# A two-layer graph attention kernel: TensorE's loop over the units of the second layer written out, ScalarE's copies of V one group later

## The chip, the core and the metric

The kernel runs on one core of one Trainium2 chip. The metric is the device time in microseconds; "before" is the median of three runs. The engines are TensorE (PE in the profile; PEld is its loading of weights), VectorE (DVE), ScalarE (ACT), GpSimd (POOL) and SyncE (SP), which here issues most of the DMAs.

## What is computed

Two graph attention layers with layernorm in front and a residual around each, for 4096 nodes with 128 features and a 4096 x 4096 adjacency matrix. The change touches the second layer, which has four heads of 32 features:

```python
h = (x @ W).reshape(N, H, D)
si, sj = einsum('nhd,d->nh', h, a1), einsum('nhd,d->nh', h, a2)
e = si[:, :, None] + sj.T[None, :, :]
e = where(e > 0, e, 0.2 * e)
e = where(adj[:, None, :] > 0, e, -9e15)
out = einsum('nhm,mhd->nhd', softmax(e, axis=-1), h).reshape(N, H * D)
return gamma * (out - mean(out)) * rsqrt(var(out) + eps) + beta
```

## The kernel before

The first layer and the load of the adjacency matrix take the time up to about 250 us. The adjacency then lies in SBUF as a byte mask, and the second layer works from that.

exp(leaky_relu(si + sj)) is a product of a factor of si and one of sj, with one pair of factors where the sum is positive and another where it is not. So each head needs two masked sums over the nodes: over the neighbours with si + sj > 0 (the *positive* pass, `pos`, k = 0) and over the others (the *negative* pass, k = 1). The masks are made as bytes and read by TensorE as fp8 weights; the moving matrix is V, the head's features times the factor of sj, split into three bf16 parts (high, middle, low) of 33 columns each, 99 columns in all.

**Units and groups.** The work is cut into 8 units, u = 0 to 7: head h = u // 2 and half c = u % 2 of the rows (16 row tiles). A unit has 8 groups g of 4 column tiles. For each group there is one of four slots in SBUF (g % 4), and

- ScalarE writes the signs of si + sj for three of the group's four column tiles (`sign`, line 400), once the slot is free, that is, once the negative pass four groups back is done (`group_done`);
- VectorE writes the fourth (`sign`, line 867), then `mask_pass` (line 967) makes the positive mask in place, TensorE's `positive(u, g)` sums over it, and after that VectorE's `negative_pass` (line 974) turns the slot into the rest mask for TensorE's `negative(u, g)`;
- TensorE's `sweep` (line 639) is 16 x 4 = 64 matmuls for either. Each is a weight load and a matmul, two instructions. The positive sums lie in PSUM banks 0 to 3, the negative ones in banks 4 to 7.

TensorE's order is positive(u, 0), negative(u - 1, 7), positive(u, 1), negative(u, 0), positive(u, 2), ... Unit 0 is written out; units 1 to 7 are one loop on the engine, `pe.Fori(1, UNITS)`, whose body is a unit of 1024 matmuls and whose semaphore waits are worked out from the loop's register. It waits for `masks` before a positive piece, for `v_ready` before an even group, for `negs` before a negative piece, and in group 0 for `reduced`, bank by bank.

VectorE's order in a unit, for each g: in g = 0 `reduce_banks` of the last unit's positive banks (line 928, four instructions); mask(g); early hooks (g = 1: `reduce_banks` of the negative banks, which waits for `group_done`; g = 2 to 6: the steps of `combine`, lines 944 to 957); sign(g + 1); negative pass(g - 1); late hooks, which are the steps of V for the next head.

**V for the next head** is made in four batches b of 8 column tiles, spread over the odd unit (h, 1) and the even unit (h + 1, 0) after it. For a batch VectorE computes `v_weighted` (line 907), ScalarE copies it to the high part (`v_high`, line 471), VectorE takes `v_remainder` (line 912), ScalarE copies that to the middle part (`v_middle`, line 475), and VectorE writes the low part (`v_low`, line 916), which sets `v_ready`. VectorE's places are (group, step, batch): in the odd unit (3, weighted, 0), (5, remainder, 0), (5, weighted, 1), (7, low, 0), (7, remainder, 1), (7, weighted, 2); in the even unit (1, low, 1), (1, remainder, 2), (1, weighted, 3), (3, low, 2), (3, remainder, 3), (5, low, 3). They stand after the mask, sign and negative pass of their group. ScalarE's places stand *before* its signs of the group.

VectorE and ScalarE run the units in loops of their own, one pass for an odd and an even unit. SyncE loads the row of si for each unit into one of two buffers (`load_si`, 1 MB, broadcast to all partitions) as soon as all masks of the unit that used the buffer before are made. All three engines are coupled by semaphores alone.

Of the kernel before, what the change touches and what calls it, by code (L numbers as in the profile page):

```python
# [16 lines left out]
H = 4  # L17
# [17 lines left out]
HALVES = 2  # L35
HT = T // HALVES
CH = HT * P
UNITS = H * HALVES
# [29 lines left out]
def build(nc, x, adj, w_fc, w_fc_t, b_fc, w_att, w1, w1_t, a, gamma, beta, eye, si_rows, x1_dram, out):  # L68
    with ExitStack() as ctx:
# [133 lines left out]

        def head_of(u):

            return u // HALVES if isinstance(u, int) else (u // HALVES).with_bounds(max_val=H - 1)

        def tile_of(tensor, t):

# [121 lines left out]
        def _(act):  # L331
# [64 lines left out]
            def sign(h, c, g, j):  # L396

                t = g * GT + j
                bias = sj[:, t, h:h + 1] if isinstance(h, int) else sj[:, t, ds(h, 1)]
                act.activation(slots[g % SLOTS][:, :, j, :].bitcast(I8), sib[c].rearrange("p (t i) -> p t i", t=HT),  # L400
                               ACT.Sign, bias=bias).then_inc(signs, 1)
# [75 lines left out]
            def unit(h, c, hooks, done=()):  # L477

                u = h * HALVES + c
                act.wait_ge(sib_in[c], h * 16 + 16)  # L480
                for g in range(GROUPS):
                    for hook in hooks.get(g, ()):
                        hook()
                    if not (isinstance(u, int) and u == 0 and g < SLOTS):
                        act.wait_ge(group_done, u * GROUPS + (g - SLOTS + 1))
                        act.nop(nofuse=True)
                    for j in range(GT - 1):
                        if (g, j) not in done:
                            sign(h, c, g, j)

            def v_hooks(h, at):

                hooks = {}
                for g, f, b in at:
                    hooks.setdefault(g, []).append(lambda f=f, b=b: f(h, b))
                return hooks
# [23 lines left out]
            for s in range(2):  # L520
                act.wait_ge(x1_out[s], 16 * (T // 2))
            with act.Fori(0, H - 1) as h:
                unit(h, 1, v_hooks(h + 1, [(5, v_high, 0), (7, v_middle, 0), (7, v_high, 1)]))
                unit(h + 1, 0, v_hooks(h + 1, [(1, v_middle, 1), (1, v_high, 2), (3, v_middle, 2), (3, v_high, 3), (5, v_middle, 3)]))
            unit(H - 1, 1, {})
            for f in range(4):
                final_sqrt(f)
# [8 lines left out]
        def _(pe):  # L536
# [109 lines left out]
            def positive(u, g):  # L646

                pe.wait_ge(masks, u * GROUPS + (g + 1))
                if g % 2 == 0:
                    pe.wait_ge(v_ready, head_of(u) * VBATCHES + (g // 2 + 1))  # L650
                pe.nop(nofuse=True)
                sweep(u, g, 0, pos_done)

            def negative(u, g):

                pe.wait_ge(negs, u * GROUPS + (g + 1))
                pe.nop(nofuse=True)
                sweep(u, g, 1, group_done)

            def unit(u):  # L660

                for g in range(GROUPS):
                    positive(u, g)
                    if g:
                        negative(u, g - 1)
                    elif not (isinstance(u, int) and u == 0):
                        negative(u - 1, GROUPS - 1)

            def mean_of_h():
# [8 lines left out]
            for g in range(1, GROUPS):  # L678
                positive(0, g)
                negative(0, g - 1)  # L680
            with pe.Fori(1, UNITS) as u:
                unit(u)
            negative(UNITS - 1, GROUPS - 1)

# [431 lines left out]
```

## Time and profile before

| | |
|---|---|
| median of 3 runs | 733.41 us (732.73 to 734.83) |
| the profiled execution | 731.02 us, of which the span from first to last instruction is 729.1 us |
| TensorE busy | 595.5 us (82%) |
| VectorE busy | 604.9 us (83%) |
| ScalarE busy | 518.2 us (71%) |
| matmuls of the second layer (line 639) | 8192, 258.7 to 693.2 us, idle before them 58.0 us |
| load of a unit's si rows, 1 MB, issue to landing | 9.1 us (median of 8) |
| mean granted TensorE clock | 0.945 of full speed |

Busy means that an instruction of the engine was running. In a row of the view in order of time, the first number is the start and the second the length in us; the number in brackets is how long the engine was idle just before, and what released it. "issue" means that the engine waited for nothing that the profile shows. Which engine released a wait is inferred by the profile: it names the last one by its time.

### The profile page before, as it was taken

The page shows a single profiled execution, that of the slowest core. Times are in us where ns is not written, and L with a number is a line of the kernel's source. Part 1 is how long each engine was busy: PE and PEld are TensorE (multiplying, and loading weights), DVE is VectorE, ACT ScalarE, POOL GpSimd, SP SyncE. Part 2 cuts the span into 40 slices and gives each one's busy share as a digit, 9 for nine tenths or more (in the row PEclk, how much of TensorE's full clock was granted, in tenths as well). Part 3 has the DMA queues.
Part 4 walks back from the last instruction along what each step waited for, and adds up shares of the span by engine and source line. Part 5 has one row for each costly group of instructions (what it writes and reads, how often), then busy time and mean ns, then how long its engine had stood idle before and what let it go on. Part 6 is the DMA issues. An engine that isn't in the chain of part 4 may idle for free.

```text
span 729.1 us, 22998 instructions
## 1 busy us (share of the span) xinstructions
PE 595.5 (82%) x9440; PEld 509.4 (70%) x9440; DVE 604.9 (83%) x1058; ACT 518.2 (71%) x502; POOL 52.5 (7%) x107
## 2 busy tenths in 40 slices
PE   2878999999999279989689699689879879979900
PEld 2634556556655179989689699689879878979900
DVE  6899788787776578899979969979959979979965
ACT  3564354444444599998969968969968969989513
POOL 0002222222232100000000000000000000000000
PEclk9999999999999679999999989999989999999965
DMA  8964999998995210200200300200300200100032
GB/s 279 403 268 176 371 317 327 340 341 304 355 339 162 48 35 4 60 3 3 62 3 3 60 4 3 60 4 3 55 8 4 47 16 3 31 4 3 4 115 87
DMA packets 44123, 85.88 MB, mean 118 GB/s; under 512 B 3456, under 2 KB 25088, under 8 KB 44032
## 3 DMA queue, kind: packets, MB, share of 16 engines
q1 hardware_dynamic: 38704, 82.13, 33.9%
q10 hardware_dynamic: 5328, 2.36, 1.1%
q8 instruction: 79, 1.29, 0.8%
q14 instruction: 12, 0.10, 0.0%
HBM read 80.22 MB, written 4.26 MB: 116 GB/s over the span
## 4 chain that ended last, share of the span: by engine, by line
DVE 25%; ACT 21%; DMA 20%; PE 16%; issue 14%; DVEq 2%; ACTq 1%; SPq 0%
ACT arena L400 19%; DMA arena<-in_adj 15%; PE ps L639 13%; DVE arena L867 4%; DVE mask L695 3%; DVE arena L967 3%; DVE arena L928 2%; DVE arena L974 2%; DMA arena<-si_rows 1%; DVE mask L700 1%; DMA mask<-in_b_fc 1%; PE ps L586 1%; DVE arena L907 1%; DVE arena L944 1%; DMA out_rows<-late 1%
## 5 line engine op out<-in xcount | busy, mean ns | idle before, releaser
L639 PE MATMUL ps<-arena 128*128 128x99 bf16 x8192 | 384.5, 210 | 58.0 <-issue 27.8
L639 PEld LDWEIGHTS ps<-arena 128*128 128x128 fp8e4 x8192 | 378.6, 99 | 64.0 <-issue 62.5
L400 ACT ACTIVATE arena<-arena,sj 128x2048 int8<-128x2048 f32 x192 | 366.2, 1988 | 17.2 <-PE ps L639 15.4
L586 PE MATMUL ps<-arena 128*128 128x388 bf16 x1024 | 178.7, 327 | 5.5 <-DVE arena L789 5.5
L967 DVE SCALAR_TENSOR_TENSOR arena<-arena,mask 128x2048 uint32<-128x2048 uint32 x64 | 146.4, 2288 | 22.7 <-ACT arena L400 22.7
L586 PEld LDWEIGHTS ps<-arena 128*128 128x128 fp8e4 x1024 | 100.0, 98 | 68.6 <-issue 6.2
L695 DVE TENSOR_SCALAR mask<-arena 128x1024 int32 (+1 forms) x108 | 76.7, 712 | 18.3 <-DMA arena<-in_adj 15.7
L867 DVE TENSOR_SCALAR arena<-arena 128x2048 int8<-128x2048 f32 x64 | 81.4, 1272 | 0.1
L974 DVE TENSOR_SCALAR arena<-arena 128x2048 uint32<-128x2048 uint32 x64 | 78.2, 1222 | 0.1
L351 ACT ACTIVATE arena<-mask 128x2048 int16 (+1 forms) x32 | 61.1, 1909 | 9.7 <-PE ps L586 3.6
L415 ACT ACTIVATE mv<-mv,eps 128x1 f32<-128x1 f32 x31 | 9.1, 295 | 74.9 <-DVE mv L817 74.9
L928 DVE TENSOR_REDUCE arena<-ps 128x132 f32<-128x396 f32 x64 | 33.9, 566 | 31.3 <-PE ps L639 28.2
L304 POOL TENSOR_TENSOR arena<-arena,beta_b 128x128 f32<-128x128 f32 x32 | 24.4, 762 | 180.6 <-DVE mv L817 168.2
L475 ACT ACTIVATE arena<-arena 128x528 bf16<-128x528 f32 x16 | 10.2, 653 | 23.6 <-DVE arena L912 23.6
L801 DVE TENSOR_REDUCE arena<-ps 128x129 f32<-128x387 f32 x32 | 17.7, 554 | 5.3 <-PE ps L586 5.3
L316 POOL TENSOR_TENSOR h_sum<-h_sum,hfeat 128x132 f32<-128x132 f32 x32 | 18.2, 568 | 11.6 <-ACT hfeat L434 8.3
L597 PE MATMUL ps<-consts,arena 128*128 128x128 f32 x32 | 9.9, 309 | 10.2 <-DVE arena L822 10.2
L500 ACT ACTIVATE std<-agg,eps 128x4 f32<-128x4 f32 x8 | 2.4, 294 | 21.4 <-DVE agg L1025 21.3
L597 PEld LDWEIGHTS ps<-consts,arena 128*128 128x128 f32 x32 | 4.5, 140 | 18.0 <-DVE arena L822 17.1
L813 DVE SCALAR_TENSOR_TENSOR arena<-arena,mv,hfeat 128x128 f32<-128x128 f32 x32 | 11.4, 357 | 6.0 <-issue 5.1
L432 ACT ACTIVATE late<-ps 128x4 f32 (+1 forms) x32 | 5.6, 175 | 14.7 <-PE ps L601 8.3
L601 PE MATMUL ps<-arena 128*128 128x136 f32 x64 | 13.1, 287 | 3.5 <-ACT arena L422 3.5
(110 smaller groups left out, 351.8 us busy)
## 6 DMA issues: line engine op xcount, KB each, us to landing
arena<-in_adj SPq DMA_DIRECT2D x108, 512.0 KB, 5.1
mask<-in_adj SPq DMA_DIRECT2D x5, 2048.0 KB, 23.2
arena<-si_rows SPq DMA_DIRECT2D x8, 1024.0 KB, 9.1
hfeat<-in_x SPq DMA_DIRECT2D x4, 512.0 KB, 6.3
x_rows<-arena ACTq DMA_DIRECT2D x32, 64.0 KB, 4.4
late<-x_rows SPq DMA_DIRECT2D x6, 256.0 KB, 3.0
out_rows<-late SPq DMA_DIRECT2D x6, 256.0 KB, 3.3
arena<-x_rows SPq DMA_DIRECT2D x2, 256.0 KB, 4.4
```

The costliest lines, as they stand in the source:

```text
L304: pool.tensor_tensor(x1_beta[:, s], x1[:, s], beta_b[:, :], ALU.add).then_inc(x1_plus, 1)
L316: pool.tensor_tensor(h_sum[:, :], h_sum[:, :], src, ALU.add).then_inc(h_summed, 1)
L351: act.activation(ring[:, s].rearrange("p b c -> p (b c)").bitcast(I16), src.bitcast(I16), ACT.Copy).then_inc(in_ring, 1)
L400: act.activation(slots[g % SLOTS][:, :, j, :].bitcast(I8), sib[c].rearrange("p (t i) -> p t i", t=HT), ACT.Sign, bias=bias).then_inc(signs, 1)
L586: ins = pe.matmul(acc[s][:, 0:G_COLS], ring[:, s, j].bitcast(FP8), G[:, j, :], start=(j == 0), stop=(j == T - 1))
L639: ins = pe.matmul(ps[:, BANKS * k + b, at:at + 3 * HW], slots[g % SLOTS][:, i, j, :].bitcast(FP8), V[:, g * GT + j, k, :], start=(g == 0 a ...
L695: dve.tensor_scalar(dst.bitcast(I8), stage[:, q, :], 0.0, float(EDGE), ALU.is_gt, ALU.mult).then_inc(compared, 1)
L801: dve.tensor_reduce(num, acc[s][:, 0:3 * W0].rearrange("p (k c) -> p c k", k=3), X_AXIS, ALU.add)
L867: dve.tensor_scalar(slots[g % SLOTS][:, :, GT - 1, :].bitcast(I8), sib[c].rearrange("p (t i) -> p t i", t=HT), bias, -1.0, ALU.is_lt, ALU. ...
L928: dve.tensor_reduce(R[:, k, b * BANK_TILES:(b + 1) * BANK_TILES], ps[:, BANKS * k + b, 0:BANK_TILES * 3 * HW].rearrange("p (t k c) -> p t ...
L967: dve.scalar_tensor_tensor(z, z, SIGN_FLIP, m, ALU.bitwise_xor, ALU.bitwise_and).then_inc(masks, 1)
L974: dve.tensor_scalar(z, z, SIGN_BITS, 1, ALU.bitwise_and, ALU.logical_shift_right).then_inc(negs, 1)
```

## The change

TensorE's loop over units 1 to 7 is written out, with plain numbers in its waits; what it issues and in which order is the same. ScalarE's copies for V stand one group later: the high part of batch 0 before the signs of group 6 of the odd unit instead of 5, and so on; the middle part of batch 0 and the high part of batch 1 move from group 7 of the odd unit to group 0 of the even one, where they come behind ScalarE's wait for the unit's si rows (`sib_in`). VectorE's order is as before.

```diff
--- before.py
+++ after.py
@@ -203,7 +203,7 @@
 
         def head_of(u):
 
-            return u // HALVES if isinstance(u, int) else (u // HALVES).with_bounds(max_val=H - 1)
+            return u // HALVES
 
         def tile_of(tensor, t):
 
@@ -520,8 +520,9 @@
             for s in range(2):
                 act.wait_ge(x1_out[s], 16 * (T // 2))
             with act.Fori(0, H - 1) as h:
-                unit(h, 1, v_hooks(h + 1, [(5, v_high, 0), (7, v_middle, 0), (7, v_high, 1)]))
-                unit(h + 1, 0, v_hooks(h + 1, [(1, v_middle, 1), (1, v_high, 2), (3, v_middle, 2), (3, v_high, 3), (5, v_middle, 3)]))
+                unit(h, 1, v_hooks(h + 1, [(6, v_high, 0)]))
+                unit(h + 1, 0, v_hooks(h + 1, [(0, v_middle, 0), (0, v_high, 1), (2, v_middle, 1), (2, v_high, 2),
+                                               (4, v_middle, 2), (4, v_high, 3), (6, v_middle, 3)]))
             unit(H - 1, 1, {})
             for f in range(4):
                 final_sqrt(f)
@@ -663,7 +664,7 @@
                     positive(u, g)
                     if g:
                         negative(u, g - 1)
-                    elif not (isinstance(u, int) and u == 0):
+                    else:
                         negative(u - 1, GROUPS - 1)
 
             def mean_of_h():
@@ -678,7 +679,7 @@
             for g in range(1, GROUPS):
                 positive(0, g)
                 negative(0, g - 1)
-            with pe.Fori(1, UNITS) as u:
+            for u in range(1, UNITS):
                 unit(u)
             negative(UNITS - 1, GROUPS - 1)
```

## Rows read from the trace of the kernel before

**Rows 1.** Waits, 307 to 643 us: engine, line, releaser; total us, times, longest.

```profile
PE ps L639 <- issue: 27.2, 6, 6.4
PE ps L639 <- DVE arena L967: 15.7, 17, 5.7
PE ps L639 <- DVE arena L974: 4.1, 9, 0.5
...
DVE arena L928 <- PE ps L639: 24.8, 6, 6.9
...
ACT arena L475 <- DVE arena L912: 23.6, 12, 6.8
ACT arena L400 <- PE ps L639: 12.6, 5, 5.8
```

**Rows 2.** TensorE in order of time: start us, us, what; idle before and releaser.

```profile
264.38 5.86 PE L639 MATMUL ps<-arena 128*128 128x99 bf16 x128 [0.61 <-issue]
...
283.61 22.98 PE L639 MATMUL ps<-arena 128*128 128x99 bf16 x512 [0.79 <-DVE arena L967]
307.44 2.38 PE L639 MATMUL ps<-arena 128*128 128x99 bf16 x50 [0.86 <-DVE arena L967]
311.46 6.48 PE L639 MATMUL ps<-arena 128*128 128x99 bf16 x142 [1.64 <-issue]
318.39 26.12 PE L639 MATMUL ps<-arena 128*128 128x99 bf16 x576 [0.45 <-DVE arena L974]
345.10 5.86 PE L639 MATMUL ps<-arena 128*128 128x99 bf16 x128 [0.58 <-DVE arena L967]
...
362.38 10.14 PE L639 MATMUL ps<-arena 128*128 128x99 bf16 x192 [5.03 <-issue]
...
376.98 3.00 PE L639 MATMUL ps<-arena 128*128 128x99 bf16 x64 [0.99 <-DVE arena L967]
380.46 8.89 PE L639 MATMUL ps<-arena 128*128 128x99 bf16 x192 [0.48 <-DVE arena L974]
389.86 5.95 PE L639 MATMUL ps<-arena 128*128 128x99 bf16 x128 [0.51 <-DVE arena L967]
...
419.46 10.59 PE L639 MATMUL ps<-arena 128*128 128x99 bf16 x192 [5.72 <-DVE arena L967]
```

**Rows 3.** VectorE in order of time, around the ends of units 1 and 2.

```profile
349.05 2.29 DVE L967 SCALAR_TENSOR_TENSOR arena<-arena,mask 128x2048 uint32<-128x2048 uint32 x1 [1.26 <-ACT arena L400]
351.26 1.28 DVE L867 TENSOR_SCALAR arena<-arena 128x2048 int8<-128x2048 f32 x1
352.46 1.22 DVE L974 TENSOR_SCALAR arena<-arena 128x2048 uint32<-128x2048 uint32 x1
...
355.51 2.00 DVE L928 TENSOR_REDUCE arena<-ps 128x132 f32<-128x396 f32 x4
357.43 2.29 DVE L967 SCALAR_TENSOR_TENSOR arena<-arena,mask 128x2048 uint32<-128x2048 uint32 x1
...
411.62 2.28 DVE L967 SCALAR_TENSOR_TENSOR arena<-arena,mask 128x2048 uint32<-128x2048 uint32 x1
```

**Rows 4.** One us of unit 2: TensorE busy (matmuls), granted clock, DMA share, GB/s.

```profile
363.40:364.40 1.00, 1.00 (x15) 0.50 0.00 0
```

**Rows 5.** ScalarE in order of time, its longest wait in unit 2.

```profile
373.89 0.66 ACT L475 ACTIVATE arena<-arena 128x528 bf16<-128x528 f32 x1 [6.25 <-DVE arena L912]
```

**Rows 6.** Busy us by engine (PE, PEld, DVE, ACT, POOL), units 2 and 3.

```profile
362.30:419.40 57.10, 48.48 (x1024) 47.49 (x1024) 50.41 (x48) 49.95 (x29) 0.00 (x0) 0.95 0.11 21
419.40:474.30 54.90, 48.43 (x1024) 47.74 (x1024) 46.34 (x49) 46.25 (x29) 0.00 (x0) 0.96 0.09 22
```

**Rows 7.** DMA from 390 to 406 us: queue, packets, MB, share; q8 carries instructions.

```profile
q8 instruction: 3, 0.05, 1.3%
```

**Rows 8.** DMA from 298.5 to 309.0 us: the only queue with packets.

```profile
q1 hardware_dynamic: 1980, 1.01, 37.7%
```

**Rows 9.** DMA from 309.0 to 312.0 us: the instruction queue.

```profile
q8 instruction: 1, 0.02, 1.9%
```

## The prediction

> **What bounds the kernel now.** I looked at the busy shares by slices first. The first layer (to about 250 us) is untouched by the change, the tail after TensorE's last matmul (693 us) too; so only the second layer between them matters. There no engine is the bound by itself. Between 307 and 643 us lie the units 1 to 6 of the PE loop, and the view of waits [rows 1] shows three engines that take turns waiting. TensorE is idle for 27.2 + 15.7 + 4.1 = 47.0 us, VectorE's reduces wait 24.8 us for TensorE, and ScalarE waits 23.6 us before its middle parts of V and 12.6 us for free slots.
>
> Then I read TensorE in order of time [rows 2]. A unit is 1024 matmuls in 16 pieces of 64; 192 matmuls without a stop take 8.89 us, so a piece is 2.93 us and a unit at least 46.9 us. The starts of units 1 and 3 are 419.46 - 307.44 = 112.0 us apart, two units, so 9 us of each unit is lost. Four kinds of loss can be told apart.
>
> (a) Where one pass of the loop ends and the next begins, TensorE stands still: 5.03 us before unit 2, 5.72 us before unit 3. The view gives the second to VectorE's mask, but the mask of unit 3, group 0 is the one from 411.62 to 413.9 us [rows 3]; it was there when TensorE stopped at 413.7. For unit 2 the mask ended at 359.72 [rows 3], and TensorE began 2.66 us later, where it else begins 0.45 us behind VectorE. The "issue" row has 27.2 us in 6 times [rows 1]; one of them is the 1.64 us of (b), so five back edges take 25.6 us, and with the 5.72 all six take 31.3 us.
>
> (b) In the first pass TensorE stops for 1.64 us after 50 matmuls [rows 2], with no branch taken there.
>
> (c) After a back edge the first matmuls run at half clock: the granted clock is 0.50, 1.2 GHz, after 5 us of standing still, where it was 1.00 before [rows 4]. The 192 matmuls from 362.38 took 10.14 us and those from 419.46 took 10.59, against 8.89: 1.25 and 1.70 us. After the shorter stop of 1.64 us there is no such loss. Six boundaries at an estimated 1.35 us make 8 us.
>
> (d) Within a unit are true waits for VectorE: 0.45 us in each unit behind the negative pass of group 0, and in an even unit 0.99 and 0.48 more [rows 2], because VectorE makes V there. The others, 0.58 before the mask piece at 345.10 and 0.51 at 389.86, come from ScalarE: VectorE had itself waited for signs. An odd unit has two of that kind (about 1.1 us), an even one two (about 0.95).
>
> Together: 47.0, less the 0.86 us at 307.44 that stays, plus 0.45 in unit 7, plus 8 of clock: 54.6 us lost between 307.44 us and TensorE's end.
>
> **The change, TensorE's loop written out.** It removes seven passes' bookkeeping and six taken branches; it adds no engine work. What ends the stop at a boundary is then VectorE's chain. Durations from [rows 3], from start to start: sign 1.20, negative pass and V's three steps (low, remainder, weighted) 3.05, four reduces 1.92, mask 2.29 to its end, then 0.45 us to TensorE.
>
> After an odd unit the chain from the end of mask 7 is 1.20 + 3.05 + 1.92 + 2.29 + 0.45 = 8.9 us. In unit 1 mask 7 ends at 351.3, 43.9 us after TensorE's start [rows 2, 3]; on the way VectorE waits for (b), 1.64, and twice for ScalarE's signs, 1.26 before mask 7 [rows 3] and as much before mask 5, 2.5 together. Without these it is 39.8 us, and the next unit can start 39.8 + 8.9 = 48.7 us after this one. TensorE itself needs 46.9 + 0.45 = 47.35, so the stop is 1.3 us. In units 3 and 5 the 1.35 us of the clock stand where the 1.64 stood; I take 1.7 us. After an even unit there is no V work; the last bank of the positive pass must be reduced (0.6), then mask and delay (2.7), less the 2.93 us piece that TensorE still has: 0.4 at least. VectorE may come to it a little late, as the 0.86 us into unit 1 shows [rows 2]; I take 0.7. Sum: 1.3 + 2 x 1.7 + 3 x 0.7 = 6.8 us in place of 31.3. None is much longer than the 1.64 us that left the clock alone, so (c) goes too.
>
> VectorE's waits for the second bank set (24.8 us) go with it: they begin when TensorE's second piece of the unit runs, and that comes 2 to 6 us earlier.
>
> **ScalarE's copies one group later.** The copies stay 8 a pair of units, 0.6 us each; nothing is added. They move behind three more sign instructions. In the kernel before, ScalarE, which may be four groups ahead, stops at the middle part of batch 2 for VectorE's remainder, 6.25 us at 373.89 [rows 5], and at the others for 0.3 to 2.3 us. One group later most of what it asks for is done. VectorE's order stays: it needs the middle part of batch 0 after mask 7. That mask needs the signs of group 7, and ScalarE copies right after them, 0.6 us or 1.2 us with the high part, while VectorE still has mask, sign and negative pass (4.5 us). So no wait is made there, nor in the even unit, where the same holds at groups 1, 3 and 5. If that cover were gone it would be 0.6 us a place. The copy before group 0 now stands behind ScalarE's wait for the next si rows; they are requested a unit earlier and land 9.1 us after their issue, so that costs nothing. TensorE's wait for V batch b comes with a mask that VectorE makes after it. What goes are the ScalarE waits in (d), 3 x 1.1 + 3 x 0.95 = 6.2 us.
>
> What remains within units is 4 x 0.45 for the odd and last, and 3 x (0.45 + 0.99 + 0.48): 7.6 us.
>
> **What the others allow.** In units 2 and 3 together VectorE was busy for 50.41 + 46.34 = 96.8 us and ScalarE for 49.95 + 46.25 = 96.2 us [rows 6]. TensorE's pair comes out at 93.8 + 0.45 + 1.92 + 1.7 + 0.7 = 98.6 us. It fits, by 2 us only.
>
> **The sum.** 54.6 - 6.8 - 7.6 = 40.2 us. That assumes instructions always in time. The trace says how they come: one 16 KB packet for 128 matmuls, three in the 16 us from 390 [rows 7]. But from 298.5 to 309.0 us not one came, while the si rows (1.01 MB) were loading [rows 8]; the next started just as that load ended [rows 9], and TensorE stood still from 309.8 to 311.5. So (b) can be a fetch held up by the load, not the loop's head, and such a load lies across each of the boundaries into units 1 to 6. The bounds are 0 and 6 x 1.64 = 9.8 us. I take 3.1, as two such stops: the other loads I see held a packet up less. Forecast: 40.2 - 3.1 = 37 us. The profiled execution took 731.02 us (span 729.1), so 694.0; the median is 2.4 above it, and I predict 696.4.
>
> The Trainium skill (Runtime: NRT & Kernel Launch, section Instruction fetch mechanics) says that sequential fetch is mostly hidden while a taken branch outside the two pages at hand stalls. This trace agrees on the branch, with (a), but its 1.64 us speaks against fully hidden; by the page alone the sum would be 40.2.
>
> **Rivals.**
> *R1, the fetch is hidden throughout.* The whole 40 us come: 693.3. For it: unit 0 is written out already, and 512 of its matmuls ran in 22.98 us on end [rows 2]. Against: the gap in the packets. With a slightly quicker boundary down to 690. Chance 0.22.
> *R2, each si load stops TensorE.* Six stops of 1.64 us, and most of it passes on, as VectorE waits for the banks of just those pieces: 40.2 - 9.8 = 30 us, 703. Chance 0.13.
> *R3, the new order of the copies gains nothing*, since ScalarE meets its waits one group later: the 6.2 us of (d) stay, 40.2 - 3.1 - 6.2, about 31 us, 702.5; with ScalarE just 2 us off the bound, some more, to 706. Chance 0.14.
> *R4, the stops are not the branch's* but a page fetch that comes with every 1024 matmuls; then only the copies help, at most 6 us: 728 to 733. Against: units 0 and 7 cross pages without a stop. Chance 0.04.
> *R5, slower:* written out, TensorE waits at each of 8 x 7 = 56 pages instead of at six edges. From 40.2/56 = 0.72 us a page it decides against the change; at 1 us it would be 16 us slower, 749. In unit 0 the only pause put down to issue is 0.61 us over seven pages [rows 2], so 0.1 a page. Chance 0.03.
> The forecast itself, 694 to 700, has 0.44.
>
> **The numbers.** 696.4. Low 689: R1 with all three engines near 97 us a pair. High 709: R2 and R3 together (40.2 - 9.8 - 6.2 = 24 us). Outside it I leave R4, R5 and some of both ends. A measurement tells 0.3% (2.2 us) from no change. Faster 0.94, within 0.3% 0.03, slower 0.03.
>
> **What would show it.** TensorE's stops at the six boundaries 0.4 to 2 us, none of 3.5 to 6.4; clock 1.00 through the units; a pair of units at 98 to 101 us in place of 112; VectorE's wait of its reduces for TensorE near nothing; ScalarE's wait before the middle parts from 23.6 to under 8 us, in part turned into waits for slots. Packets of instructions later than 6 us after the one before, with a TensorE stop behind them, would be R2. Waits of mask on signs of over 1 us in odd units would be R3. The prediction fails if stops over 3 us stay at the boundaries, or new ones stand at every page.

## The result

The changed kernel takes 689.47 us (median of 4 runs, 688.38 to 690.85) against 733.07 us of the kernel before on the same chip: ratio 0.9415, 95% interval 0.9377 to 0.9453. That is 43.6 us less, where 37 us were forecast (696.4 us); the time lies inside the range by 0.5 us. Six more runs in a later set gave 0.9404 (0.9365 to 0.9443).

The page of the changed kernel, span and busy times with their shares:

```profile
span 687.6 us, 22846 instructions
...
PE 584.0 (85%) x9440; PEld 499.6 (73%) x9440; DVE 603.2 (88%) x1058; ACT 515.8 (75%) x502; POOL 53.4 (8%) x107
```

VectorE's and ScalarE's busy times hardly moved (604.9 to 603.2 and 518.2 to 515.8 us). TensorE's fell by 11.5 us, most of it the half clock that is gone, and the span by 41.5 us. The waits from 307 to 643 us, as in [rows 1]:

```profile
PE ps L640 <- DVE arena L968: 9.6, 10, 1.8
PE ps L640 <- DVE arena L975: 4.2, 10, 0.6
PE ps L640 <- issue: 3.3, 2, 2.1
...
DVE arena L929 <- PE ps L640: 2.3, 2, 1.8
...
ACT arena L400 <- PE ps L640: 5.7, 7, 2.4
```

TensorE's idle time of 47.0 us has become 17.1 us, and the row "issue" went from 27.2 to 3.3. VectorE's wait for the second bank set went from 24.8 to 2.3 us. ScalarE's 23.6 us before the middle parts have no row any more; in their place are 5.7 us for free slots, less than the 12.6 of before. TensorE in order of time, units 1 to 4, against [rows 2]:

```profile
309.50 2.56 PE L640 MATMUL ps<-arena 128*128 128x99 bf16 x54 [0.61 <-DVE arena L968]
313.30 6.32 PE L640 MATMUL ps<-arena 128*128 128x99 bf16 x138 [1.25 <-issue]
319.97 37.25 PE L640 MATMUL ps<-arena 128*128 128x99 bf16 x832 [0.36 <-DVE arena L975]
359.03 8.70 PE L640 MATMUL ps<-arena 128*128 128x99 bf16 x192 [1.81 <-DVE arena L968]
368.08 3.02 PE L640 MATMUL ps<-arena 128*128 128x99 bf16 x64 [0.35 <-DVE arena L975]
372.09 3.00 PE L640 MATMUL ps<-arena 128*128 128x99 bf16 x64 [0.99 <-DVE arena L968]
375.67 31.75 PE L640 MATMUL ps<-arena 128*128 128x99 bf16 x704 [0.57 <-DVE arena L975]
407.62 1.53 PE L640 MATMUL ps<-arena 128*128 128x99 bf16 x31 [0.20 <-DVE arena L968]
411.25 7.40 PE L640 MATMUL ps<-arena 128*128 128x99 bf16 x161 [2.10 <-issue]
419.01 37.25 PE L640 MATMUL ps<-arena 128*128 128x99 bf16 x832 [0.35 <-DVE arena L975]
458.06 8.70 PE L640 MATMUL ps<-arena 128*128 128x99 bf16 x192 [1.80 <-DVE arena L968]
```

The boundaries stop TensorE for 1.81 us (into unit 2), 0.20 (unit 3), 1.80 (unit 4); units 5 to 7 repeat 0.20, 1.80, 0.20. A run of 832 matmuls, 13 pieces, has no stop in it, where there were three runs of 576, 128 and 128. Two stops are left with no engine behind them: 1.25 us in unit 1 and 2.10 us in unit 3, both inside the first piece. The clock, in the column after the engines' busy times (PE, PEld, DVE, ACT, POOL), for units 2 to 5:

```profile
359.03:554.75 195.72, 185.04 (x4096) 183.18 (x4097) 192.37 (x193) 191.02 (x113) 0.00 (x0) 1.00 0.11 24
```

It is 1.00 all through, where one us of unit 2 had 0.50 [rows 4]. VectorE is busy for 192.37 of 195.72 us, 98.3%, and ScalarE for 97.6%.

One measure is used below for all kernels, *the loop's part*: from TensorE's start of unit 1 to its last matmul. Before it was 693.2 - 307.4 = 385.7 us [rows 2], after it is 652.5 - 309.5 = 343.0 us: 42.7 us less. The layers before and the tail differ by a us or two from run to run, whatever the kernel, and this measure leaves them out. It is read from one trace of each kernel, and the traced execution of the kernel before was 2.4 us under the median; so the run times stand beside it. In the changed kernel it came out at 343.0 us in two traces (E5).

### The profile page after: what moved, and what is told of

The parts are those of the page before. It is cut to its first block, busy times and chain, and to the rows that moved or that the text cites. A ratio compares the mean times of both kernels' runs of the same rounds, so it can differ in the third digit from the quotient of the medians.

```text
span 687.6 us, 22846 instructions
## 1 busy us (share of the span) xinstructions
PE 584.0 (85%) x9440; PEld 499.6 (73%) x9440; DVE 603.2 (88%) x1058; ACT 515.8 (75%) x502; POOL 53.4 (8%) x107
## 4 chain that ended last, share of the span: by engine, by line
DVE 32%; PE 23%; DMA 20%; issue 13%; ACT 8%; DVEq 3%; ACTq 0%; SPq 0%
PE ps L640 20%; DMA arena<-in_adj 15%; ACT arena L400 6%; DVE arena L868 6%; DVE arena L968 5%; DVE mask L696 4%; DVE arena L975 2%; DVE arena L945 1%; DVE arena L929 1%; DMA mask<-in_b_fc 1%; DMA arena<-si_rows 1%; DVE mask L701 1%; PE ps L587 1%; DVE arena L908 1%; DMA out_rows<-late 1%
## 5 line engine op out<-in xcount | busy, mean ns | idle before, releaser
L640 PE MATMUL ps<-arena 128*128 128x99 bf16 x8192 | 372.4, 208 | 27.1 <-DVE arena L968 19.4
L640 PEld LDWEIGHTS ps<-arena 128*128 128x128 fp8e4 x8192 | 368.7, 97 | 30.9 <-issue 30.5
L587 PEld LDWEIGHTS ps<-arena 128*128 128x128 fp8e4 x1024 | 100.0, 98 | 68.6 <-issue 6.3
L696 DVE TENSOR_SCALAR mask<-arena 128x1024 int32 (+1 forms) x108 | 76.9, 714 | 19.3 <-DMA arena<-in_adj 16.6
L598 PE MATMUL ps<-consts,arena 128*128 128x128 f32 x32 | 9.9, 310 | 11.6 <-DVE arena L823 11.4
L602 PEld LDWEIGHTS ps<-arena 128*128 128x128 f32 x64 | 11.6, 196 | 6.1 <-ACT arena L422 4.1
```

What stands on the lines that cost most here:

```text
L587: ins = pe.matmul(acc[s][:, 0:G_COLS], ring[:, s, j].bitcast(FP8), G[:, j, :], start=(j == 0), stop=(j == T - 1))
L602: pe.matmul(psF[s][:, 0:D + 2 * H], hT[:, s], w1_aug, start=True, stop=True).then_inc(feat_ps, 1)
L640: ins = pe.matmul(ps[:, BANKS * k + b, at:at + 3 * HW], slots[g % SLOTS][:, i, j, :].bitcast(FP8), V[:, g * GT + j, k, :], start=(g == 0 a ...
L696: dve.tensor_scalar(dst.bitcast(I8), stage[:, q, :], 0.0, float(EDGE), ALU.is_gt, ALU.mult).then_inc(compared, 1)
```

## The experiments

### E1 to E4: the parts, fewer edges, no loads

E1 is the change without its second part:

```diff
-                unit(h, 1, v_hooks(h + 1, [(6, v_high, 0)]))
-                unit(h + 1, 0, v_hooks(h + 1, [(0, v_middle, 0), (0, v_high, 1), (2, v_middle, 1), ...]))
+                unit(h, 1, v_hooks(h + 1, [(5, v_high, 0), (7, v_middle, 0), (7, v_high, 1)]))
+                unit(h + 1, 0, v_hooks(h + 1, [(1, v_middle, 1), (1, v_high, 2), (3, v_middle, 2), ...]))
```

> TensorE's loop is written out, ScalarE's copies stay in their old places. If the prediction's split is right (the copies give back only the waits of TensorE that come from ScalarE, 6.2 us), this takes 6 to 8 us more than the full change, about 696 us, and TensorE shows waits of about 0.55 us behind VectorE's mask twice in each unit, with VectorE waiting for ScalarE's signs. Rival: with the branches gone ScalarE is the near bound, its old places cost it more than that (it waits for VectorE's remainder in every even unit and can't catch up), and this takes 700 to 704 us. If the copies did nothing: 689 to 690 us.

703.88 us, ratio 0.9576 (0.9528 to 0.9624); the loop's part 357.5 us, 28.2 less than before, 14.5 more than the full change. TensorE in order of time, the end of unit 1 and the starts of units 2 and 4:

```profile
344.86 5.96 PE L639 MATMUL ps<-arena 128*128 128x99 bf16 x128 [0.48 <-DVE arena L967]
351.34 5.86 PE L639 MATMUL ps<-arena 128*128 128x99 bf16 x128 [0.53 <-DVE arena L967]
359.82 8.70 PE L639 MATMUL ps<-arena 128*128 128x99 bf16 x192 [2.62 <-DVE arena L967]
...
460.98 10.30 PE L639 MATMUL ps<-arena 128*128 128x99 bf16 x192 [2.62 <-DVE arena L967]
```

The two waits that come from ScalarE are there as forecast (0.48, 0.53). The stop after an odd unit is 2.62 instead of 1.80 us, and into unit 4 the next 192 matmuls take 10.30 us instead of 8.70: half clock again. The rival (700 to 704 us) was right: once the branches are gone the copies' places are worth about twice the 6.2 us, 14.5 by the loop's part and 11.8 by the ratios (0.9576 - 0.9415 of 733.07 us).

E2 is the other half alone: the kernel before with the new places of the copies and `pe.Fori(1, UNITS)` kept.

> The loop stays, ScalarE's copies stand one group later. If the stops at the back edges are the branch's, they stay here: six stops of 3.5 to 6.4 us, half clock behind each, and only the waits that come from ScalarE go, 6 us at most: 727 us. With the full change at 689.5 the branches would then be worth 37 us. Rival (the stops come from ScalarE or VectorE and not from the branch): most of the gain comes here already, under 715 us. If the copies help only once the branches are gone: 731 to 733 us.

728.53 us, ratio 0.988 (0.9824 to 0.9936), 7.0 us less than the median before; the loop's part 382.7 us, 3.0 less than before. TensorE in order of time, at the edges into units 2, 3 and 7:

```profile
320.30 37.25 PE L640 MATMUL ps<-arena 128*128 128x99 bf16 x832 [0.45 <-DVE arena L975]
363.66 10.58 PE L640 MATMUL ps<-arena 128*128 128x99 bf16 x192 [6.11 <-DVE arena L968]
...
420.45 11.16 PE L640 MATMUL ps<-arena 128*128 128x99 bf16 x192 [6.53 <-issue]
...
642.10 2.38 PE L640 MATMUL ps<-arena 128*128 128x99 bf16 x50 [3.19 <-issue]
```

Within a unit E2 looks like the changed kernel (832 matmuls in 37.25 us). But its stops at the edges are longer than before, 6.11, 6.53, 6.00, 6.79, 6.57 and 3.19 us, 35.2 in all against 31.3, and the 192 matmuls behind the first five take 10.58 to 11.27 us. So the edges took back part of what the copies gave. The instruction packets (queue q8) show how. At the five edges with a load beside them, two packets come together as the load ends (at 358.8 and 359.0 us before unit 2) and TensorE goes on 4.6 to 4.9 us after the first of them. In the kernel before one comes there (at 359.5 us before unit 2), and TensorE goes on 2.9 to 3.0 us later.

By the loop's part the two halves give 28.2 and 3.0 us, together 31.2, and both at once 42.7. By the ratios they give 4.2% and 1.2%, together 5.4%, and both at once 5.9%: a difference of 3 us, no more than the intervals of E1 (0.5% either way) and E2 (0.6%) allow. So how much of the saving was lost at the edges is open, between 3 and 11 us.

E3 keeps the new places and writes unit 1 out, with two units in the loop's body:

```diff
-            with pe.Fori(1, UNITS) as u:
-                unit(u)
+            unit(1)
+            with pe.Fori(2, UNITS, 2) as u:
+                unit(u)
+                unit(u + 1)
```

> Copies late; TensorE's unit 1 is written out and units 2 to 7 are a loop with two units in its body: two back edges instead of six, into units 4 and 6. If each back edge has a price of its own, it is seen only there: a stop of 5 to 6 us instead of 1.8, and about 1.7 us of half clock, 2 x (3.7 + 1.7) = 11 us over the full change, 700 us. If the stop comes with every 1024 matmuls, or with the entry into a loop, there are more than two such stops and the time is nearer to the copies alone.

708.14 us, ratio 0.9636 (0.9592 to 0.9681); the loop's part 362.3 us. TensorE in order of time, all rows with over 1.7 us and no engine behind them:

```profile
311.92 6.32 PE L640 MATMUL ps<-arena 128*128 128x99 bf16 x138 [1.79 <-issue]
...
410.47 9.50 PE L640 MATMUL ps<-arena 128*128 128x99 bf16 x174 [2.75 <-issue]
...
462.52 10.03 PE L640 MATMUL ps<-arena 128*128 128x99 bf16 x192 [4.85 <-issue]
...
517.33 9.14 PE L640 MATMUL ps<-arena 128*128 128x99 bf16 x174 [3.66 <-issue]
...
569.22 11.20 PE L640 MATMUL ps<-arena 128*128 128x99 bf16 x192 [4.97 <-issue]
```

The long stops with 10.03 and 11.20 us for 192 matmuls behind them stand where the two back edges are, into units 4 and 6 (4.85, 4.97), and at no other boundary. So the long stop belongs to the taken branch; neither every 1024 matmuls nor the loop's entry brings one (into unit 2 TensorE stops for 2.10 us, released by VectorE). The instruction packets of the whole program say the same. The kernel before, E3 and the changed kernel have

```profile
q8 instruction: 79, 1.29, 0.8%
q8 instruction: 71, 1.16, 0.7%
q8 instruction: 67, 1.10, 0.6%
```

With six, two and no back edges that is two more packets for each taken branch. At each back edge of the kernel before and of E3 TensorE begins again 2.9 to 3.3 us after a packet, as the next one comes.

The load plays a part at the edge, too. The one edge of the kernel before with no load beside it, into unit 7, has the shortest stop, 3.54 us. The five others take 27.8 us together, 10 us more than five times 3.54; at each of them that packet came within 1 us of the load's end (at 359.5 us for a load from 352.6 to 359.7). By this estimate 10 of the 31.3 us are the load's and the branch's together. The loop kept, with the load in four, was not run.

The loop's part is 19.3 us over the full change, where 11 were expected: the other three stops, 1.79, 2.75 and 3.66 us inside units 1, 3 and 5, make 8.2 us instead of 3.35, and behind the last two 174 matmuls take 9.50 and 9.14 us, half clock again.

E4 is the full change without the `load_si` calls for heads 1 to 3; all heads then use the si rows of head 0, so it leaves out a part of what is to be computed.

> The full change without the six loads of si rows for heads 1 to 3 (all heads use head 0's si rows, so this part of the computation is left out). If the two stops of 1.25 and 2.10 us with no releaser, into units 1 and 3, come from an instruction packet held up by the load, both are gone and nothing else changes: 3.4 us less, 686 us, and the packets come every 5 to 6 us without a gap. If they belong to the code (a page edge, a wait), they stay and the time stays at 689.5 us.

684.72 us, ratio 0.9301 (0.9257 to 0.9345); the loop's part 339.4 us, 3.6 less than the full change. TensorE in order of time, the starts of units 1 and 3, which in the changed kernel were broken after 54 and 31 matmuls:

```profile
309.37 8.70 PE L636 MATMUL ps<-arena 128*128 128x99 bf16 x192 [0.61 <-DVE arena L964]
...
406.19 8.70 PE L636 MATMUL ps<-arena 128*128 128x99 bf16 x192 [0.20 <-DVE arena L964]
```

Both stops are gone, and every other row of units 1 to 7 is the same to 0.1 us or so. There is no loop in either kernel, so such a stop needs no loop; it stands in the changed kernel after 54 matmuls of unit 1 as it stood after 50 before [rows 2].

### E5 to E8: the load cut up, and work given to GpSimd

E5 is the changed kernel again, beside the next three.

> The full change itself once more, so that the next three are compared with it on one chip. About 0.9415 of the kernel before. The stops of 1.25 and 2.10 us into units 1 and 3 should stand at the same places if they depend on how the packet of instructions falls against the si load, within some tenths of a us.

690.19 us, ratio 0.9404 (0.9365 to 0.9443). The loop's part is 343.0 us again; the two stops stand at the same places, with 1.79 and 1.52 us instead of 1.25 and 2.10.

E6 cuts each load in four:

```diff
-                    sp.wait_ge(masks, (h * HALVES + (c - 1)) * GROUPS)
-                    load_si(h, c)
+                    for part in range(4):
+                        sp.wait_ge(masks, (h * HALVES + (c - 1)) * GROUPS + part)
+                        at = c * HT + 4 * part
+                        src = si_by_head[ds(h, 1), at:at + 4].rearrange("a t i -> (a t) i")
+                        sp.dma_start(sib[c].rearrange("p (t i) -> p t i", t=HT)[:, 4 * part:4 * part + 4],
+                                     src.partition_broadcast(P)).then_inc(sib_in[c], 16)
...
-                act.wait_ge(sib_in[c], h * 16 + 16)
+                act.wait_ge(sib_in[c], h * 64 + 16)
```

A part is 4 of 16 row tiles, 256 KB; VectorE's wait changes in the same way.

> The full change with each si load for heads 1 to 3 cut into four loads of 256 KB, issued after the masks of the last unit and of the first three groups of the next. Everything is still loaded. If the load holds up the instruction packet only as long as it lasts, four short ones hold it up by 2 us at most, both stops go, and this is 3 to 3.5 us faster than the full change (0.5%), as without loads. If what counts is that there is any load near the unit's start, stops stay or there are more of them.

684.2 us, ratio 0.9329 (0.9292 to 0.9365); the loop's part 339.3 us, as without loads. The packets on the DMA queues of the changed kernel from 400.0 to 408.9 us (q1 carries the si rows) and then to 411.5 us:

```profile
q1 hardware_dynamic: 1862, 0.95, 55.3%
...
q8 instruction: 1, 0.02, 2.1%
```

and of E6 from 398.0 to 407.5 us, around its start of unit 3 at 404.4:

```profile
q1 hardware_dynamic: 1056, 0.52, 18.6%
q8 instruction: 2, 0.03, 1.3%
```

In the changed kernel the packet before this had come at 397.4 us, and from 400.0 to 408.9 us none came; the next came at 409.0, when 202 of the load's 2064 packets were left. TensorE stopped at 409.15 and started at 411.25 us. With the load in four two packets came through in about the same time, and in units 1 to 7 no stop is left without an engine behind it.

The late packet and the stop go together in every trace with the load in one piece: inside a unit TensorE begins again 2.2 to 2.4 us after it (309.2 and 311.46 us in the kernel before; 311.0 and 313.30, 409.0 and 411.25 in the changed one; 309.7 and 311.92, 408.2 and 410.47, 515.0 and 517.33 in E3). Not each load costs a stop. Before the two stops of the changed kernel the packets were 11.1 and 11.6 us apart. Before units 2 and 4 they were 10.3 and 10.5 us apart, and TensorE stood for VectorE there at the time (1.81 and 1.80 us, no longer than in E6). In the load from 500.6 to 509.1 us packets came at 503.2 and 508.3. So a load delays a packet for most of its time but not always to its end, and where the next packet is due decides what it costs.

E7 moves VectorE's first step of V for heads 1 to 3 to GpSimd, in a loop of its own:

```diff
+            with pool.Fori(1, H) as h:
+                for b in range(VBATCHES):
+                    t = b * VB
+                    pool.wait_ge(group_done, h * (HALVES * GROUPS) + (2 * b + 2 - GROUPS))
+                    pool.wait_ge(v_ready, h * VBATCHES + (b - 1))
+                    src = hfeat[:, t:t + VB, ds(h, 1), :].rearrange("p t a w -> p t (a w)")
+                    for k in range(2):
+                        ins = pool.tensor_tensor(work[:, b % 2, k], src,
+                                                 bd[:, t:t + VB, k, ds(h, 1)].to_broadcast([P, VB, HW]), ALU.mult)
+                    ins.then_inc(v_f32, 1)
```

> The full change with the first step of V (weighted, two multiplications a batch) for heads 1 to 3 on GpSimd instead of VectorE: 0.69 us less of VectorE per batch, 2.8 us a pair of units. If VectorE alone is the bound of the changed kernel (it was busy 98.3% of units 2 to 5), a pair goes from 96.7 to about 94, 7 to 8 us less in all. If ScalarE is as near (busy 97.6% there, 95.5 us a pair), the pair can't fall under 95.5 us and the gain is 1 to 3 us. If GpSimd and VectorE get in each other's way in SBUF, VectorE's instructions beside it are longer and the gain is nothing or negative.

704.53 us, ratio 0.9615 (0.9569 to 0.9661): 14 us slower than the changed kernel. ScalarE waits for GpSimd before the high part of batch 0, 15.0 us in three times (the first two multiplications took GpSimd 10.6 us together, though its spans are rough), and VectorE then waits for signs. TensorE's longest stops are now inside the odd units, after 12 of their 16 pieces (2.64, 2.65 and 2.64 us), with the half clock behind them: the last four pieces take 13.03 us, where 256 matmuls of unit 0 take 11.63.

E8 is E6 with that step and the high part's copy on GpSimd, so that no other engine waits between the two.

> The load in four, and GpSimd computes both the weighted step and the high part's copy for heads 1 to 3, so that ScalarE loses 4 copies (2.2 us) and VectorE 2.8 us a pair of units. If the two engines together are the bound, a pair comes to about 94 us (2.7 us less), 8 us over three pairs, plus 3 us of the stops: 11 us faster than the full change. If TensorE's own work and its waits on order at the unit's edge are the bound by now, no more than 5 us. If GpSimd is slow enough to be late (each batch then costs VectorE's remainder a wait), slower than the load in four alone.

688.97 us, ratio 0.9385 (0.935 to 0.942); the loop's part 342.8 us, 3.5 more than E6. VectorE has 5.5 us less to do in units 2 to 5 (8 batches of 0.69 us from start to start in E6; the 6.1 us of the multiplications' row, 16 of 423 ns, count their overlap twice). The groups of instructions in those units, in E6 (line, engine, operation, count, busy us, mean ns):

```profile
L972 DVE SCALAR_TENSOR_TENSOR arena<-arena,mask 128x2048 uint32<-128x2048 uint32 x32 | 73.0, 2281 | 0.0
...
L933 DVE TENSOR_REDUCE arena<-ps 128x132 f32<-128x396 f32 x32 | 17.0, 563 | 1.3
...
L949 DVE TENSOR_TENSOR arena<-arena 128x528 f32<-128x528 f32 x8 | 5.3, 700 | 0.0
```

and in E8, where GpSimd works beside it:

```profile
L984 DVE SCALAR_TENSOR_TENSOR arena<-arena,mask 128x2048 uint32<-128x2048 uint32 x32 | 74.7, 2335 | 0.0
...
L340 POOL TENSOR_TENSOR arena<-hfeat,late 128x264 f32 x16 | 36.8, 2316 | 146.9 <-PE ps L656 106.2 <-DVE arena L933 40.7
L945 DVE TENSOR_REDUCE arena<-ps 128x132 f32<-128x396 f32 x32 | 17.0, 562 | 1.3
...
L961 DVE TENSOR_TENSOR arena<-arena 128x528 f32<-128x528 f32 x8 | 7.0, 918 | 0.0
```

and the windows of those four units, E6 and E8:

```profile
355.84:549.22 193.38, 184.79 (x4096) 183.09 (x4097) 192.13 (x193) 192.03 (x114) 0.00 (x0) 1.00 0.09 25
...
357.13:552.82 195.69, 185.44 (x4097) 183.25 (x4097) 194.43 (x177) 187.90 (x106) 47.62 (x24) 1.00 0.09 24
```

VectorE's first combining step went from 700 to 918 ns, the masks from 2281 to 2335. Its busy time rose from 192.13 to 194.43 us although 5.5 us of work had left it, so nearly 8 us were lost beside GpSimd. The Trainium skill (SBUF — State Buffer, section SBUF: two separate sides) says that a VectorE operation with two SBUF inputs and a GpSimd operation that reads SBUF lock each other out. The trace agrees in that these two steps have two SBUF inputs and grew, while the reduces out of PSUM stayed (563 and 562 ns). But the negative pass, with one input, grew a little as well (from 1217 to 1241 ns), and no run separates the lock from another reason.

### E9 to E12: what the copies' places are worth, and VectorE's order

All four have the loop written out and the load in four, and none of them has a stop in units 1 to 7 without an engine behind it. E9 has all copies in the old places, E10 only the three of the odd unit in the new ones, E11 only the five of the even unit.

> Loop written out, si load in four, all copies in their old places. The partner of the load in four (684.2 us, 0.933 of before): the difference is what the copies' places are worth with the loop written out and no held-up packets. The prediction's 6.2 us would make it 690; what the loop alone showed against the full change makes it 698 to 700. If it is the latter, TensorE's clock should fall to 0.50 behind some stops of 2.6 us, and VectorE should wait for signs about 15 us in all.

> As before, but the three copies that stand in the odd unit (high 0 before group 6; middle 0 and high 1 into group 0 of the next unit) have their new places, the five of the even unit their old ones. With the old places VectorE waits 1.2 us for signs twice in an odd unit, and those waits are followed by the longer stop (2.6 us) and the half clock, so if the odd ones carry most of it this is within 3 us of the load in four, 686 us. If each copy counts alike, it lies in the middle, about 691.

> The counterpart: the five copies of the even unit in their new places, the three of the odd unit in their old ones. If the odd ones carry most, this is nearly as slow as all in old places, 694 to 698 us, with stops of 2.6 us after odd units. If each copy counts alike, about 691.

| kernel | median us | ratio | the loop's part, us |
|---|---|---|---|
| E9, all old | 702.47 | 0.9533 (0.9488 to 0.9578) | 355.5 |
| E11, even moved | 695.92 | 0.9449 (0.9417 to 0.9482) | 348.8 |
| E10, odd moved | 690.67 | 0.9367 (0.9336 to 0.9399) | 345.2 |
| E6, all moved | 684.2 (other chip) | 0.9329 (0.9292 to 0.9365) | 339.3 |

In the loop's part the odd ones are worth 10.3 us, the even ones 6.7, all 16.2: they add up to within 1 us. E9's rows, the end of unit 1 and the starts of units 2 and 4, and its clock in one us behind each of the two starts (after the busy us and the count of matmuls):

```profile
345.19 5.96 PE L643 MATMUL ps<-arena 128*128 128x99 bf16 x128 [0.48 <-DVE arena L971]
351.67 5.86 PE L643 MATMUL ps<-arena 128*128 128x99 bf16 x128 [0.53 <-DVE arena L971]
360.14 8.70 PE L643 MATMUL ps<-arena 128*128 128x99 bf16 x192 [2.61 <-DVE arena L971]
...
461.28 9.97 PE L643 MATMUL ps<-arena 128*128 128x99 bf16 x192 [2.62 <-DVE arena L971]
...
461.30:462.30 1.00, 1.00 (x13) 0.50 0.01 3
360.20:361.20 1.00, 1.00 (x24) 1.00 0.01 3
```

So the odd unit's 10.3 us are three times the waits 0.48 + 0.53, three times 0.8 more of stop (2.61 for 1.80), twice 1.27 of half clock (9.97 for 8.70; the same stop into unit 2 had none), and 2.3 in late starts too small for the view: 576, 128 and 128 matmuls take 26.21 + 5.96 + 5.86 = 38.03 us, the 832 in one run 37.25. In E11 it is the other way round: behind the same stop of 2.62 us the 192 matmuls into unit 2 take 10.30 us and those into unit 4, behind 2.61, take 8.70. Neither of my two guesses fits both kernels: E11's time and stops are those of the first (694 to 698 us, 2.6 us), E10's time is that of the second (691). The odd ones carry more, but not most. VectorE's 14.8 us of waits for signs in E9 were as expected.

E12 is E6 with VectorE's weighted step of batch 2 moved from after group 7 of the odd unit to after group 0 of the even one.

> The load in four and the copies' new places, but VectorE's weighted step of batch 2 moves from the end of the odd unit to the end of group 0 of the even one, out of the chain that sets TensorE's stop there. That stop should fall from 1.80 to about 1.1 us. If VectorE is the bound (busy 99% of a pair), the 0.7 us come back as a wait a little later and a pair stays at 96.7 us, 684 us in all. If the stop itself were the loss, a pair takes 96.0 us and it is 2 us faster. If ScalarE, which now waits for this step before group 2, falls behind, it is slower and VectorE waits for signs.

684.64 us, ratio 0.9298 (0.9264 to 0.9333), the same as E6 within the intervals; the loop's part 338.6 us. TensorE's start of unit 2 and its next run in E6 and in E12:

```profile
355.84 8.70 PE L644 MATMUL ps<-arena 128*128 128x99 bf16 x192 [1.80 <-DVE arena L972]
364.90 3.02 PE L644 MATMUL ps<-arena 128*128 128x99 bf16 x64 [0.36 <-DVE arena L979]
...
354.80 8.70 PE L644 MATMUL ps<-arena 128*128 128x99 bf16 x192 [1.11 <-DVE arena L972]
364.26 3.02 PE L644 MATMUL ps<-arena 128*128 128x99 bf16 x64 [0.76 <-DVE arena L979]
```

The stop fell from 1.80 to 1.11 us, as expected, and the next wait rose from 0.36 to 0.76. From unit 2's start to unit 4's it is 96.42 us instead of 96.70. So 0.3 of the 0.7 us stayed, less than the intervals of the run times can show. The place of a step hardly counts where the engine is busy for 99.4% (192.13 of 193.38 us in E6); ScalarE did wait, 2.6 us in three times, and had it to spare.

## Why the prediction was right, point by point

The stops, the clock and the waits came as forecast, so the mechanism held; the number held by 0.5 us. The forecast's own band, 694 to 700 us, was missed. 689.47 lies where R1 (693.3, down to 690 with a quicker boundary) and the low end were put, though R1's premise is false; the low end's other premise, 97 us a pair, came true (96.7). What the sum was short by, some 6 us, lies in the copies: the loop alone gave about what it was put at, the copies about twice as much.

- **(a), the stops at the edges are the branch's.** Shown by E3: long stops stand only where a back edge is, with two more instruction packets for each. That the si load lengthens five of them, by an estimated 2 us each, was not in the prediction, which put the load only to (b). The case in the trace, that the mask was ready long before TensorE began, was sound, and so was not to believe the row that gave the second stop to VectorE.
- **The stops that take their place.** Forecast 1.3, 1.7, 1.7 and 0.7 us three times, 6.8 in all; measured 1.81, 1.80, 1.80 and 0.20 three times, 6.0, and 0.20 is under the 0.4 that was given as the least. VectorE's chain after an odd unit sets them, and moving a step out of the chain moved the stop (E12).
- **Within units.** Forecast 7.6 us, measured 1.4 for the odd and last units' single waits (0.36, 0.35, 0.35, 0.35) and 5.7 for the even ones (0.35 + 0.99 + 0.57, three times), 7.1.
- **The fetch held up by the si load.** Forecast as two stops, 3.1 us; two stops, 3.35 us, and E4 and E6 show the cause. The number of two was a guess between none and six, without a place for them, so part of the hit is luck. The rule weighed in the prediction (the Trainium skill, Runtime: NRT & Kernel Launch, section Instruction fetch mechanics), that sequential fetch is mostly hidden, holds for all but these two places of the changed kernel.
- **The clock.** That no half clock is left was right. Its size was off: against 8.70 us, which 192 matmuls take in the changed kernel, the six runs behind the edges of before (10.14, 10.59, 10.30, 10.49, 10.05, 9.96) lost 9.3 us, not 8.
- **A term that was left out** is 3.5 us of late starts inside TensorE's runs. The piece of 2.93 us was read from 192 matmuls in 8.89 us, called "without a stop" (a third of it is 2.96; 2.93 is half of the 5.86 us for 128). The changed kernel has them in 8.70. In the trace of before the 65th and the 129th of those 192 start 101 and 156 ns behind the one ahead, all others 43 to 48 ns; since a matmul's record lasts 0.2 us, the view shows no idle time. In the same way 576 + 128 + 128 matmuls took 26.12 + 5.86 + 5.86 us before against 37.25 in one run, 0.6 us an odd unit, and an even unit had 0.6 as well (3.02 + 3.00 + 8.89 + 5.95 + 17.49 against 3.02 + 3.00 + 31.75): 3.5 us in three pairs. The forecast for the loop's part was 37.1; with these 3.5, 1.3 of clock and 1.0 of stops and waits it is 42.9, and 42.7 was measured.
- **The split between the two parts** was wrong. The term for the copies, 6.2 us, held only ScalarE's own waits in (d). With the loop written out the places gave 14.5 us (E1), and with the packets in time 16.2 (E6, E9): the late starts go with them (E2 has 832 matmuls in 37.25 us with the loop kept), and so do 0.8 us of stop after each odd unit and the half clock behind two of those stops. The loop alone was forecast at 37.1 - 6.2 = 30.9 us and gave 28.2 of the loop's part, 31.7 by the medians of its set. The sum took the stops after odd units (1.3 and 1.7 us) with ScalarE's waits already gone; in E1 they are 2.62. R3's "about 31 us" is this same sum, so that E1 came near it bears out the loop's part of the sum and not R3.
- **The size of a saving depended on the other one.** The prediction added the two parts. By the loop's part they don't add (3.0 us for the copies with the loop kept, 14.5 without it); by the run times the difference is within the noise (E2).
- **It fits by 2 us.** A pair was forecast at 98.6 us; from unit 4 to unit 6 it took 554.75 - 458.06 = 96.7, the same pieces being shorter. VectorE is busy for 98 to 99% of that and E12 shows that moving one of its steps gives next to nothing, so it is taken to be the bound now. No run shows it alone: those that took work from it (E7, E8) brought GpSimd into its way.
- **The rivals.** R1 (all of the fetch hidden) is out by the two stops, R2 (a stop at each load) since there were two and not six, R4 by E3. Of R5 the changed kernel shows nothing: runs of 832 and 896 matmuls cross pages without a gap that the view lists. R3 came true in no part, E9 to E11 show what it denied.

## What to carry to other kernels

A loop on TensorE with a body of 1024 matmuls paid at every taken branch, here 3.2 to 6.8 us and mostly half clock behind it; writing it out took that away. A saving ahead of such a stop can be lost in it in part, so remove the stop first and then measure the rest again. In this kernel, with the engines coupled almost without slack, the waits of 0.48 and 0.53 us on TensorE came with three times their length in stops and clock (E9, E10); and a long DMA can starve an engine of instructions even without a branch, which cutting it into pieces mends (E6, 684.2 us, 0.9329, is the fastest here together with E12).

## What the runs showed of the hardware

- Instruction packets of 16 KB come late beside data: with a load of 1 MB running none came for 9 to 10 us, in the kernel before [rows 8] and in the changed one (400.0 to 408.9 us), though one came within another such load (503.2 us); with four loads of 256 KB they came. TensorE began again 2.2 to 2.4 us after a late packet.
- A taken branch brought two more instruction packets (79, 71 and 67 with six, two and no back edges). With no load beside it the stop was 3.2 to 3.5 us (two cases), with one 4.8 to 6.8.
- The same stop of 2.6 us left the clock at 1.00 into unit 2 and at 0.50 into unit 4 in E9; by the time of the 192 matmuls behind it, it was the same in E1 and the other way round in E11. The stops of 1.8 us had full speed behind them each time.
- GpSimd beside VectorE made a VectorE instruction with two SBUF inputs about 220 ns longer (700 to 918 ns), and cost more than the work it took over: nearly 8 us for 5.5 (E8).
- Late starts of under 0.2 us are inside what the view in order of time shows as one run: the same count of matmuls should be compared between runs (8.89 and 8.70 us for 192) before one is called free of stops.
